# Loading x in six transfers a queue, and interleaving the first two attention groups of an attention and mixture-of-experts kernel

### What does this kernel compute?

```python
def attn(x):                      # r = 4 strided slices, segments of 64
    xs = x.reshape(B, g, seg, r, D)
    scores = jnp.einsum('bgqrd,bgkrd->brgqk', xs, xs) / sqrt(D)
    probs = jax.nn.softmax(scores, axis=-1)
    out = jnp.einsum('brgqk,bgkrd->bgqrd', probs, xs)
    return out.reshape(B, S, D) / r

x = x + layernorm(attn(layernorm(x)))
x = x + layernorm(ffn(layernorm(x)))   # top 2 of 16 experts by softmax + bias, capacity 320,
                                       # each silu(x @ w1) * (x @ w3) @ w2, plus the mean of 2 shared experts
```

### What was edited?

x is loaded by six transfers on each queue instead of four: two with the tiles of group 0, two with those of group 1, two with those of groups 2 and 3; each of the three parts has a semaphore of its own, so that they are waited for apart. `BY_SCALAR` goes from 2 to 1: ScalarE norms group 0 alone, VectorE norms group 1 too, after the statistics of all four groups; GpSimd no longer forms a shift for group 1. TensorE and ScalarE take group 0 through scores and exponentials before the scores of group 1, and the attention of group 0 stands ahead of the scores of group 1. The wait of the third and fourth transposes on the copies is for the group that used the same bank.

```diff
--- before.py
+++ after.py
@@ -45,7 +45,7 @@
 ADDED_BY_VECTOR = (2, 3)
 IN_SECOND = 4
 SCALED = (1, 2)
-BY_SCALAR = 2
+BY_SCALAR = 1
 START = 4
 
 
@@ -267,13 +267,12 @@
 
         def load_x(eng, r2):
 
-            for half_ in range(2):
-                a = CH // 2 * half_
+            for part_, (a, end) in enumerate(((0, 2), (2, 4), (4, 8))):
                 for rp in range(2):
-                    eng.dma_start(tiles(xs_in)[r2][rp][:, a:a + CH // 2], tiled(x)[r2][rp][:, a:a + CH // 2]).then_inc(s_x[half_], 16)
+                    eng.dma_start(tiles(xs_in)[r2][rp][:, a:end], tiled(x)[r2][rp][:, a:end]).then_inc(s_x[part_], 16)
 
         s_id, s_const, s_w, s_bias = sem("identity_loaded"), sem("constants_loaded"), sem("weights_loaded"), sem("bias_loaded")
-        s_x = [sem("x_first_half_loaded"), sem("x_second_half_loaded")]
+        s_x = [sem("x_first_group_loaded"), sem("x_second_group_loaded"), sem("x_last_groups_loaded")]
         s_zero, s_pad, s_hw = sem("zeros_set"), sem("pad_row_written"), sem("htab_written")
         s_half, s_set = sem("half_set"), sem("fills_set")
         s_var = [sem(f"var{k}_ready") for k in range(4)]
@@ -607,7 +606,7 @@
                 ac.wait_ge(s_ht, b + 1)
                 s_.activation(hT[:, 512 * b:512 * b + 512], bank[b % 2][:, :], ACT.Identity).then_inc(s_htc, 1)
 
-            norm_x(0), norm_x(1), copy_xT(0), copy_xT(1), exponentials(0), exponentials(1), copy_xT(2)
+            norm_x(0), copy_xT(0), exponentials(0), copy_xT(1), exponentials(1), copy_xT(2)
             copy_xT(3), exponentials(2), exponentials(3)
 
             def gate_exponentials(part_):
@@ -738,7 +737,7 @@
 
             v.memset(idle[:], 0.0).then_inc(s_idle, 1)
             for b in range(B):
-                dv.wait_ge(s_x[b // 2], 64)
+                dv.wait_ge(s_x[min(b, 2)], 64)
                 stats(0, b, lambda i, t: xs_in[:, t, :])
             for b in range(BY_SCALAR, B):
                 dv.wait_ge(s_r[0], BY_SCALAR + b + 1)
@@ -1123,7 +1122,7 @@
                 if b == 0:
                     pe.wait_ge(s_id, 16)
                 else:
-                    pe.wait_ge(s_xtc, max(b - 1, 1)) if b >= 2 else None
+                    pe.wait_ge(s_xtc, b - 1) if b >= 2 else None
                 for t in range(4):
                     last = t_.transpose(bank[b % 2][:, 128 * t:128 * t + 128], xn[:, 4 * b + t, 0:D], ident)
                 last.then_inc(s_xt, 1)
@@ -1165,7 +1164,7 @@
             pe.wait_ge(s_idle, 1)
             with pe.Fori(0, 8):
                 keep_clock(7, 4)
-            transpose_x(0), transpose_x(1), scores(0), scores(1), attend(0), transpose_x(2)
+            transpose_x(0), scores(0), transpose_x(1), attend(0), scores(1), transpose_x(2)
             attend(1), transpose_x(3), scores(2), scores(3)
             keep_clock(0, 4)
             attend(2)
```

### Where does the old version spend its time?

The page is one execution under the profiler, slowest core; times in us unless marked ns, Lnnn a source line. Parts: engine busy times, 40 slices in busy tenths (PEclk is TensorE's granted clock), DMA queues, the critical chain, the costliest instruction groups (busy, mean ns, idle before and its releaser), DMA issues.

```text
span 136.1 us, 2811 instructions
## 1 busy us (share of the span) xinstructions
PE 115.0 (85%) x863; PEld 88.5 (65%) x865; DVE 95.3 (70%) x469; ACT 58.8 (43%) x160; POOL 58.5 (43%) x85
## 2 busy tenths in 40 slices
PE   6995999999999998998787579999999999699000
PEld 2434986776987766876565346775776999699000
DVE  0199499996699989898798884687241992087850
ACT  0329667766299833353151333353543000007170
POOL 7066026765993100000003778787755720045620
PEclk9999999999999999999999999999999999999975
DMA  3993000000096620000006752374112008700336
GB/s 88 252 336 89 0 0 0 5 2 0 20 341 258 240 82 0 5 0 0 7 3 208 190 167 60 84 125 74 39 39 65 15 3 319 295 5 0 77 77 154
DMA packets 11446, 12.66 MB, mean 93 GB/s; under 512 B 1580, under 2 KB 9390, under 8 KB 11426
## 3 DMA queue, kind: packets, MB, share of 16 engines
q1 hardware_dynamic: 8162, 7.02, 16.7%
q0 software_dynamic: 1472, 3.64, 9.9%
q10 hardware_dynamic: 1792, 1.77, 4.3%
HBM read 7.54 MB, written 5.05 MB: 92 GB/s over the span
## 4 chain that ended last, share of the span: by engine, by line
PE 56%; DVE 17%; DMA 9%; ACT 5%; issue 4%; POOL 4%; ACTq 1%; POOLq 0%; SPq 0%; DVEq 0%
PE bank L1186 7%; PE bank L1191 7%; PE bank L1343 6%; PE bank L1119 5%; DMA y<-ytab 4%; PE bank L1376 3%; DMA x_in<-in_L_attn_x 3%; PE bank L1332 3%; PE bank L1333 3%; DVE junk L1004 3%; PE bank L1146 3%; PE bank L1206 3%; PE bank L1161 3%; PE bank L1137 3%; PE bank L1228 3%
## 5 line engine op out<-in xcount | busy, mean ns | idle before, releaser
L455 POOL TENSOR_TENSOR rstd<-var,half 128x4 f32<-128x4 f32 x16 | 16.6, 1035 | 29.4 <-DVE var L733 21.6
L501 POOL DMA_INDIRECT xg<-htab,tok x13 | 13.2, 1013 | 32.6 <-DVE tok L1011 29.5
L638 ACT ACTIVATE gu<-bank 128x256 f32<-128x256 f32 x32 | 13.7, 439 | 20.8 <-PE bank L1191 20.8
L1186 PE MATMUL bank<-hT,w1s 128*128 128x256 f32 x64 | 20.4, 400 | 0.0
L1191 PE MATMUL bank<-hT,w3s 128*128 128x256 f32 x64 | 19.6, 387 | 0.0
L1119 PE MATMUL bank<-idle 128*128 128x512 bf16 x59 | 15.3, 411 | 1.4 <-DVE idle L739 1.3
L526 POOL DMA_INDIRECT ytab<-ye,dst x13 | 13.4, 1032 | 5.8 <-issue 3.0
L1228 PE MATMUL bank<-w2m,gu 128*128 128x128 f32 x128 | 14.7, 276 | 0.3 <-issue 0.3
L1228 PEld LDWEIGHTS bank<-w2m,gu 128*128 128x128 f32 x128 | 14.4, 192 | 0.5 <-issue 0.5
L639 ACT ACTIVATE upc<-bank 128x256 f32<-128x256 f32 x32 | 13.7, 439 | 0.0
L579 ACT ACTIVATE xn<-bank,shift,rstd 128x128 f32<-128x128 f32 x12 | 4.5, 457 | 20.6 <-POOL shift L571 20.6
(11 more groups left out here) (168 smaller groups left out, 217.5 us busy)
## 6 DMA issues: line engine op xcount, KB each, us to landing
ytab<-zeros POOLq DMA_DIRECT2D x8, 256.0 KB, 4.0
htab<-h SPq DMA_DIRECT2D x4, 264.0 KB, 2.8
y<-ytab ACTq DMA_DIRECT2D x2, 512.0 KB, 5.7
y<-ytab SPq DMA_DIRECT2D x2, 512.0 KB, 6.6
out<-x_in SPq DMA_DIRECT2D x7, 128.0 KB, 2.6
cst<-in_constants SPq DMA_DIRECT2D x1, 661.5 KB, 6.0
w1e<-in_L_ffn_ew SPq DMA_DIRECT2D x5, 128.0 KB, 2.1
w3e<-in_L_ffn_ew SPq DMA_DIRECT2D x5, 128.0 KB, 2.2
```

The source lines that it names most:

```text
L455: g_.tensor_tensor(rstd[k][:, q], var[k][:, q], half[:], ALU.pow).then_inc(s_r[k], 1)
L501: g_.indirect_dma_start(out=xg[:, place, :], out_offset=None, in_=htab[:, :], in_offset=bass.IndirectOffsetOnAxis(ap=rows_at, axis=0), bou ...
L638: s_.activation(gu[:, at, half_], bank[UP_BANK[u]][:, 0:256], ACT.Silu)
L1186: t_.matmul(bank[UP_BANK[u]][:, 0:256], w1s[:, k // HB, 128 * (k % HB):128 * (k % HB) + 128], hT[:, at:at + 256], start=True, stop=True)
```

### What were the times without the change?

| | |
|---|---|
| time, median of 3 runs | 137.88 us (136.73 to 138.39) |
| profiled execution: time | 137.96 us |
| profiled execution: span | 136.1 us |
| TensorE busy | 115.0 us, 85% of the span |
| VectorE busy | 95.3 us, 70% |
| ScalarE busy | 58.8 us, 43% |
| GpSimd busy | 58.5 us, 43% |
| chain that ended last, by engine | PE 56%, DVE 17%, DMA 9%, ACT 5% |
| one copy of a transposed group by ScalarE (L589) | 0.57 to 0.60 us |

### What was predicted before the run?

A serial chain from x's arrival through norms and TensorE to the last scores was taken to set the pace; of 2 us won by group 0 about 0.5 reaches the rest: 137.88 - 0.5 is 137.4 us, range 136.1 to 138.5.

### Did it help?

New time over old: 1.0121, so slower.

The kernel became slower: 139.60 us (median of 6 runs) against 138.31 us (6 runs of the kernel before), a ratio of 1.0121 with a 95% interval from 1.0072 to 1.0171. The profiled execution took 139.62 us with a span of 137.8 us.

A forecast was written before the change was run, and what follows sets the result against it.

The forecast's parts named there:

- The start: Start of the kernel: x arrives at 5.1 us, 1.1 us earlier; group 0 normed at 9.8, TensorE free at 9.91.
- The clock-keeping matmuls hold TensorE until 9.91 us: TensorE before the first transpose: matmuls on zeros occupy it until 9.91 us, just after group 0 is normed at 9.8.
- From there to the last scores: TensorE and ScalarE after the first transpose: group 0 ready to attend near 13.0 us, last scores near 19.2 instead of 19.78.
- Group 1 pays: VectorE norms group 1 after all four groups' statistics, by 12.2 us against 12.44; its scores stand behind group 0's attention.
- The other side: Loading of x: six issues a queue bring x no earlier, its last part later; group 1 normed at 13.3, kernel 138.7 us.

### Why was the prediction wrong?

**The main cause.** The kernel took 1.2% longer (139.60 against 138.31 us) because the identity matrix, which the first transpose needs, came late, and because the new order made everything behind that transpose longer. In the profiled executions the last scores of the attention ended at 21.10 instead of 19.78 us, and the gate's first matmuls came 1.25 us later, of 1.7 us by which the span grew; the rest arose in a GpSimd stretch of the experts' scatter that varied from run to run. 0.45 us of the 1.32 is the start: the six transfers of x pushed the identity to a landing at 11.3 us, so the first transpose began at 11.40 us instead of 10.95, although its group was normed at 8.96. 0.87 us is the length: from that transpose to the last scores there is now one chain of waits between TensorE and ScalarE, 9.70 us long where it was 8.83.

The runs bear this out. With the order alone put back the ratio to the kernel before fell from 1.0121 to 1.0043. With SyncE's constants and weights held back until the identity had landed, which then came at 8.1 us, it fell to 1.0035. With both it was 0.9997. The order and VectorE's norm, without the new transfers, gave 1.0093; the transfers alone gave 0.9954 with an upper bound of 1.0000, although the identity was as late there: TensorE then had both groups' transposes and scores back to back and caught up. So neither the late identity nor the transfers cost time by themselves; the late identity costs it where a chain of waits hangs on it.

The shares are not settled. The order is worth 0.8% with the constants as they were and 0.4% with them held back; holding them back is worth 0.9% in the new order. The intervals of single ratios, about half a per cent to either side, allow no finer split. A third part may be the norm of group 1 by VectorE: in the old order and with the six transfers the ratio was 0.9954 with ScalarE norming group 1 and 1.0043 with VectorE. Their intervals just overlap, and no run puts the norm back alone, so this stays open.

**The start: group 0 normed at 9.8 us, TensorE free at 9.91, so the first transpose at 9.9.** This step failed. It followed x from arrival to norm and took the end of the clock-keeping matmuls (matmuls on zeros that run ahead of the real ones) as the only other bound. The transpose has a third thing to wait for, the identity, and that wait stands in the diff. Before, the identity landed 5.7 us after an issue at 3.77 us, so at 9.5, hidden behind a norm that ended at about 10.9. The two added issues on ScalarE's queue moved its issue to 5.09, and it landed at 11.3. The early x was real: group 0 arrived at 4.2 us, earlier than the 5.1 that was forecast, and was normed by 8.96. It then waited for 2.4 us.

**The clock-keeping matmuls hold TensorE until 9.91 us.** That was the end in one execution. The same 32 matmuls ended between 9.7 and 11.2 us in the profiled executions. With the identity at 8.1 us they ended at 10.97 by the chain and set the start of the first transposes, so in that execution even without the late identity much of what the early x could give was not to be had.

**From there to the last scores: 19.2 - 9.9 = 9.3 us.** The mechanism was right, with every step of group 0 and group 1 in turn, and the size was a little short: 9.70 us measured in the changed kernel, 9.67 with the constants held back, 9.74 with the old transfers. Most of the gap is a slip in the sum: transposes until 17.5 us and then 2.01 us of scores give 19.5, not 19.2. What is left is of the size of the hand-overs between the engines, eight of 0.02 to 0.04 us each on the chain, which the bare durations leave out. The prediction took this chain as the price of a first transpose one microsecond earlier. Its sum was 9.9 + 9.3 = 19.2 us; what happened was 11.40 + 9.70 = 21.10. Of the 1.9 us between them 1.5 are the start.

**Group 1 pays: normed at 12.2 us against 12.44.** About right, in part by luck: VectorE began at 10.90 and needs 1.05 us a group, so 11.95. It was to begin 5.9 us after x arrived; x arrived 0.9 us sooner than forecast, and VectorE then stood 0.66 us waiting for the last part. That group 1 now hangs on that part was seen, and priced at 0.8 us as the way to the other side. In the runs with six transfers it came between 7.9 and 8.9 us, except where the identity was moved ahead of its two transfers on ScalarE's queue: there it landed at 11.9 us, group 1 was transposed at 16.0, TensorE fell to half its clock, and the kernel took 142.99 us.

**The other side: x no earlier and its last part later, 138.7 us.** A slower kernel came, but by another way. x came earlier, and what was late was not x.

That the loads issued by SyncE slow the identity is shown: the same 64 KB, issued at the same instant, took 3.0 us instead of 6.2 once SyncE held back the 661 KB of constants and the weights behind them. Which of these two does it is not told apart. The Trainium skill, "DMA: Bandwidth & Descriptors", section "Issuing engines are not separate DMA queues", says that transfers issued by different engines run on the same 16 DMA engines and interleave there. The two landing times agree with it; how the engines share between the two queues is not shown by any run here.

### What carries over to other kernels?

Before a chain is started earlier, list every wait of its first instruction and write down when each of them ends, the small constants too: one that had 1.4 us of slack became the next bound here, and two added issues ahead of it moved it by 1.3 us. An order that finishes one group first pays only if the start really comes forward by more than its exposed waits cost; two groups back to back let TensorE catch up after a late start (with the transfers alone 8.1 us from the first transpose to the last scores, where the interleaved order took 9.7). And a norm placed behind the statistics of all groups waits for the last transfer of all.

### What did the runs show of the hardware that was not expected?

- The 64 KB of the identity took 3.0 to 3.1 us from issue to landing with the large loads held back, and 5.7 to 6.7 us where SyncE issued its 661 KB within 0.4 us of it. Issued 1.7 us ahead of them, with the last two x transfers of its queue issued in between, it took 3.5 us; then the last x transfer on that queue, 128 KB, was the one issued 0.4 us ahead of the constants, and it took 6.9 us on the chain of waits.
- The first 32 matmuls on zeros took between 8.5 and 10.0 us from one execution to the next, with a granted clock of 1.00 shown in every stretch of them. Their pace differed all the same: between 5 and 7 us the shortest of these executions began 11 of them and the longest 6. Why is open.
- In the run with the identity ahead of the last two x transfers TensorE stood idle for 3.55 us; after that the granted clock was 0.50, the 1.2 GHz level, and four transposes took 1.11 us instead of 0.60. The busy times by stretch of that run (stretch and length in us, busy time of PE, PEld, DVE, ACT and POOL with instruction counts, granted clock, DMA share, GB/s):

```profile
12.00:14.00 2.00, 0.47 (x5) 0.28 (x3) 1.93 (x14) 0.76 (x2) 0.43 (x1) 1.00 0.48 125
14.00:16.00 2.00, 0.00 (x0) 0.00 (x0) 1.93 (x13) 0.00 (x0) 1.54 (x2) 0.82 0.00 0
16.00:20.00 4.00, 3.98 (x19) 3.98 (x20) 3.11 (x16) 0.60 (x1) 0.06 (x1) 0.50 0.01 2
```
